# LayerNorm moments of six blocks from a second layout of x, and the order of sums, norms and the product with V

## The diff under test

For blocks 2 to 7 mean and variance come from a second copy of x with tokens on partitions (xNt), loaded in pieces of 128 x 1024 and cast to bf16. VectorE takes moments of each piece; a matmul of ones with a diagonal matrix spreads the 512 means, and another the 512 reciprocal deviations, over the partitions. The matmuls of ones with x and its squares, and the squares, stay for blocks 0 and 1 only. Buffers are shared for it: the pieces use the buffers of the values, of a rotation temporary and of the keys; that temporary moves to a PSUM bank, and the key norms alternate between two banks. In attention the sum over keys and the query norm come ahead of the product with V of their step, and the bound of a segment one step earlier.

```diff
+K_MOMENTS = ((), (), (0,), (1,), (2,), (3,), (4, 5), (6, 7))
+        nat = [vst[:, 0:1024], vst[:, 1024:2048], t2[:].bitcast(BF16), ko[:]]
 # GpSimd
+            def load_nat(u):
+                n, j, i = 2 + u // 16, (u % 16) // 4, u % 4
+                b = u % 2 + 2 * (u % 16 // 8)
+                if u % 16 == 0:
+                    e.wait_ge(st_v, 16 * 2 * (n - 1))
+                    e.wait_ge(dv_xn, 4 * n)
+                if u % 16 == 9:
+                    e.wait_ge(act_ksq, NKV * n)
+                    for k in range(2):
+                        e.wait_ge(st_k[k], 16 * 4 * n)
+                if u >= 2:
+                    e.wait_ge(dv_bn, 2 * (u - 1))
+                e.dma_start(out=nat[b], in_=xNt[n, j][:, i * 1024:(i + 1) * 1024]).then_inc(ld_nat[b], 16)
             for tb in range(2, NTB):
+                for u in range(16 * (tb - 2), 16 * (tb - 2) + 2):
+                    load_nat(u)
                 load_x(tb)
+                for u in range(16 * (tb - 2) + 2, 16 * (tb - 1)):
+                    load_nat(u)
 # VectorE
+            def moments(u):
+                j, i = u // 4, u % 4
+                b = u % 2 + 2 * (u % 16 // 8)
+                e.wait_ge(ld_nat[b], 16 * (4 * (u // 16) + u % 8 // 2 + 1))
+                if i == 0 and j:
+                    e.wait_ge(dv_mv, j)
+                for h in range(2):
+                    a = 6 * (2 * i + h)
+                    e.bn_stats(bnst[:, a:a + 6], nat[b][:, h * 512:(h + 1) * 512]).then_inc(dv_bn, 1)
+                if i == 3:
+                    e.wait_ge(dv_bn, 2 * (u + 1))
+                    e.bn_aggr(mv[:, 2 * (j % 4):2 * (j % 4) + 2],
+                              bnst[:].rearrange("p (n s) -> p n s", s=6)).then_inc(dv_mv, 1)
+            def normalise(n):
...
+                e.wait_ge(dv_mv, 4 * (n - 1))
...
+                e.tensor_tensor(kout[0].rearrange("p (j t) -> p j t", j=4), eye,
+                                m2[:, :, 0:1].to_broadcast([128, 4, 128]), ALU.mult).then_inc(dv_dg, 1)
+                e.wait_ge(act_rstd, n + 1)
+                e.tensor_tensor(kout[1].rearrange("p (j t) -> p j t", j=4), eye,
+                                rs[:].unsqueeze(2).to_broadcast([128, 4, 128]), ALU.mult).then_inc(dv_dg, 1)
...
+                for i, row in enumerate((m_sb, r_sb)):
+                    e.wait_ge(pe_mr, 2 * (n - 2) + i + 1)
+                    e.tensor_copy(row, Pv[i][:]).then_inc(dv_mr, 1)
...
             def kmax(i):
-                e.reduce_max(kn[:, i:i + 1], Mb[:], axis=AX.X).then_inc(dv_kn, 1)
+                e.reduce_max(kn[:, i:i + 1], (Mb, Qb)[i % 2][:], axis=AX.X).then_inc(dv_kn, 1)
             def keys(tb):
-                    e.tensor_mul(t2[0:64, :], K[64:128, :], sinb[64:128, :]).then_inc(dv_kt, 1)
+                    e.tensor_mul(Pv[1][0:64, :], K[64:128, :], sinb[64:128, :]).then_inc(dv_kt, 1)
...
                     if g > 1:
                         kmax(i - 2)
+                    if 1 <= tb and tb + 1 < NTB:
+                        for u in K_MOMENTS[g]:
+                            moments(16 * (tb - 1) + u)
             for tb in range(NTB):
-                stats(tb)
+                if tb < 2:
+                    stats(tb)
+                else:
+                    for u in range(8, 16):
+                        moments(16 * (tb - 2) + u)
+                    normalise(tb)
                 keys(tb)
 # ScalarE
+            def rstd_nat(n):
+                e.wait_ge(dv_mv, 4 * (n - 1))
+                e.activation(rs[:].unsqueeze(2), mv[:].rearrange("p (j s) -> p j s", s=2)[:, :, 1:2],
+                             AF.Ln, bias=EPS).then_inc(act_ln, 1)
...
             def value(tb, j):
...
+                if j == 0 and 1 <= tb and tb + 1 < NTB:
+                    e.wait_ge(dv_bn, 2 * (16 * (tb - 1) + 8))
             def values(tb):
...
-                    if with_stats and j == 4:
-                        rstd(tb + 1)
+                    if tb + 1 < NTB and j == 2:
+                        rstd_nat(tb + 1)
 # TensorE
             def knorm(i):
-                if i:
-                    e.wait_ge(dv_kn, i)
-                e.matmul(Mb[:], onec[:], stsq[i % 2], start=True, stop=True).then_inc(pe_kn, 1)
+                if i >= 2:
+                    e.wait_ge(dv_kn, i - 1)
+                e.matmul((Mb, Qb)[i % 2][:], onec[:], stsq[i % 2], start=True, stop=True).then_inc(pe_kn, 1)
+            def spread_stats(n):
+                e.wait_ge(dv_k, NKV * n)
+                for i in range(2):
+                    e.wait_ge(dv_dg, 2 * (n - 2) + i + 1)
+                    e.matmul(Pv[i][:], onec[:], kout[i], start=True, stop=True).then_inc(pe_mr, 1)
             def value(tb, j):
-                    if c in v_at(j) and v_at(j).index(c) < len(todo):
-                        stats(tb + 1, todo[v_at(j).index(c)])
+                    if j == 4 and c == 28 and 1 <= tb and tb + 1 < NTB:
+                        spread_stats(tb + 1)
...
-                weighted(k)
-                for q, c0, c1 in FILL[k]:
-                    qpiece(q, c0, c1)
                 if k in DENOM:
                     denom(DENOM[k], norms)
                     dens += 1
                 if k in NORM:
                     qnorm(NORM[k], dens)
                     norms += 1
+                weighted(k)
+                for q, c0, c1 in FILL[k]:
+                    qpiece(q, c0, c1)
```

More of the change, by code:

```diff
@@ L187, in build_program @@
     xTt = din("xTt", [NTB, 128, NCD * TW])
+    xNt = din("xNt", [NTB, 4, 128, D])
     xqt = din("xqt", [NSLOT, 128, NCD * TW])
@@ L267, in build_program @@
         idf = sb("idf", [128, 8], F32)
-        e8b = sb("e8b", [8, 128], BF16)
+        bnst = sb("bnst", [128, 48], F32)
+        mv = sb("mv", [128, 8], F32)
+        rs = sb("rs", [128, 4], F32)
         br_b = sb("br_b", [128, NKV], F32)
@@ L281, in build_program @@
         sct = X1[:, 15664:15728]
+        e8b = X1[0:8, 15744:15872]
+        nat = [vst[:, 0:1024], vst[:, 1024:2048], t2[:].bitcast(BF16), ko[:]]
         pS = [en(nc.psum_tensor("pSA", [128, 1024], F32)),
@@ L299, in build_program @@
         ld_wr = sem("ld_wr")
+        ld_e8 = sem("ld_e8")
+        ld_nat = [sem(f"ld_nat{i}") for i in range(4)]
+        pe_mr = sem("pe_mr")
+        dv_bn = sem("dv_bn")
+        dv_mv = sem("dv_mv")
+        dv_dg = sem("dv_dg")
+        dv_mr = sem("dv_mr")
         ld_bm = sem("ld_bm")
@@ L383, in build_program @@
             nc.const_aps.register(F32, val, cvt[:, i:i + 1])
-        NCONST = 16 * 6
+        NCONST = 16 * 5
         def fchunk(x, c):
@@ L409, in sync_prog @@
             e.dma_start(out=idf[:], in_=ident_f).then_inc(ld_const, 16)
-            e.dma_start(out=e8b[:], in_=E8).then_inc(ld_const, 16)
             e.dma_start(out=br_b[:], in_=br).then_inc(ld_const, 16)
@@ L473, in sync_prog @@
             e.wait_ge(pe_v, 8 * NTB)
+            e.dma_start(out=e8b, in_=E8).then_inc(ld_e8, 16)
             load_kv(0)
@@ new lines, in normalise @@
+            def normalise(n):
+                xb = XB[n % 2]
+                m2 = mv[:].rearrange("p (j s) -> p j s", s=2)
+                eye = idb[:].unsqueeze(1).to_broadcast([128, 4, 128])
+                e.wait_ge(dv_mv, 4 * (n - 1))
+                e.wait_ge(act_ksq, NKV * n)
+                for b in range(2):
+                    e.wait_ge(st_k[b], 16 * 4 * n)
+                e.tensor_tensor(kout[0].rearrange("p (j t) -> p j t", j=4), eye,
[3 more added lines that the diff above has]
+                                rs[:].unsqueeze(2).to_broadcast([128, 4, 128]), ALU.mult).then_inc(dv_dg, 1)
+                e.wait_ge(pe_kn, NKV * n)
+                for i, row in enumerate((m_sb, r_sb)):
+                    e.wait_ge(pe_mr, 2 * (n - 2) + i + 1)
+                    e.tensor_copy(row, Pv[i][:]).then_inc(dv_mr, 1)
+                for i in range(4):
+                    x4 = xb[:].rearrange("p (h c t) -> p h c t", h=2, c=NCD)[:, :, 8 * i:8 * (i + 1), :]
+                    e.wait_ge(ld_x[n % 2][i], 16 * (n // 2 + 1))
+                    if i == 0:
+                        e.wait_ge(dv_mr, 2 * (n - 1))
+                    e.tensor_tensor(x4, x4, spread(m_sb), ALU.subtract).then_inc(dv_sub, 1)
+                    e.wait_ge(dv_sub, 4 * n + i + 1)
+                    e.tensor_tensor(x4, x4, spread(r_sb), ALU.mult).then_inc(dv_xn, 1)
@@ L599, in keys @@
                     e.tensor_mul(t1[:], K, cosb).then_inc(dv_kt, 1)
-                    e.tensor_mul(t2[0:64, :], K[64:128, :], sinb[64:128, :]).then_inc(dv_kt, 1)
-                    e.tensor_mul(t2[64:128, :], K[0:64, :], sinb[0:64, :]).then_inc(dv_kt, 1)
+                    e.tensor_mul(Pv[1][0:64, :], K[64:128, :], sinb[64:128, :]).then_inc(dv_kt, 1)
+                    e.tensor_mul(Pv[1][64:128, :], K[0:64, :], sinb[0:64, :]).then_inc(dv_kt, 1)
                     e.wait_ge(dv_kt, 3 * (i + 1))
@@ L605, in keys @@
                         e.wait_ge(act_ksq, i - 1)
```

(32 more changed lines are left out.)

## What the kernel has to compute

```python
xn = (x - mean(x)) / sqrt(var(x) + 1e-5)          # x: (4, 4096, 4096)
q, k, v = xn @ Wq, xn @ Wk, xn @ Wv               # 32 query heads, 8 key/value heads of 128
q, k = rope(q), rope(k)
s = softmax(causal(q k^T / sqrt(128))) v          # float32 softmax
s = concat(s) @ Wo
scores = 8 * softmax(xn @ Wr^T + br)              # 8 routed low-rank terms, r = 16
g = silu(2 * einsum(xn @ A^T, B, scores))
return x + s * g
```

## Where the time went without the edit

| what | value |
|---|---|
| time, median of 3 runs | 4251.0 us (4239.0 to 4330.15) |
| profiled execution, its own time | 4222.6 us |
| span of the slowest core in it | 4221.1 us |
| TensorE matmuls busy | 4000.0 us, 95% |
| VectorE busy | 2229.8 us, 53% |
| ScalarE busy | 1813.7 us, 43% |
| chain that ended last, TensorE's share | 87% |

### One profiled run, no edit

One profiled execution on the slowest core, in us unless ns is written; L12 is line 12 of the kernel. 1 busy time (PEld: TensorE's weight loads), 2 busy tenths in 40 slices (PEclk: granted clock), 3 DMA queues, 4 the chain that ended last, 5 costly groups with the idle time before them and its releaser, 6 DMA issues.

```text
span 4221.1 us, 55773 instructions; the slowest of 8 cores (4197.6 to 4221.1 us)
## 1 busy us (share of the span) xinstructions
PE 4000.0 (95%) x17802; PEld 1763.9 (42%) x18140; DVE 2229.8 (53%) x2537; ACT 1813.7 (43%) x2172; POOL 81.7 (2%) x147
## 2 busy tenths in 40 slices
PE   6899999999999999999989999999999999999999
PEld 2344444444434444444433444444443444444444
DVE  3224333243248888888885888888884111111111
ACT  2221222212037777777764777777778300000000
POOL 1000000000000000000000000000000000000000
PEclk9999999999999999999999999999999999999999
DMA  9633321333422222222241222222221554444442
GB/s 173 115 75 78 78 55 38 78 83 75 142 56 59 46 67 62 57 61 46 61 135 45 46 56 56 51 56 56 56 56 48 202 128 109 115 110 108 115 112 68
DMA packets 95495, 340.89 MB, mean 81 GB/s; under 512 B 10096, under 2 KB 28656, under 8 KB 76528
## 3 DMA queue, kind: packets, MB, share of 16 engines
q0 software_dynamic: 24688, 153.17, 21.3%
q1 hardware_dynamic: 69376, 167.36, 12.1%
q10 hardware_dynamic: 1152, 16.78, 1.2%
HBM read 406.54 MB, written 83.89 MB: 116 GB/s over the span
## 4 chain that ended last, share of the span: by engine, by line
PE 87%; DMA 4%; DVE 4%; issue 3%; ACT 2%; DVEq 0%; ACTq 0%; SPq 0%
PE qbank L1001 20%; PE pSB L1178 10%; PE pSA L1178 10%; PE pSB L964 10%; PE pv L1051 10%; PE pSA L942 7%; PE pSA L1027 5%; PE pSB L1027 5%; DMA kfs<-ko 4%; ACT R L889 2%; PE pv L921 1%; PE mbank L1089 1%; PE pv L918 1%; DVE XB L726 1%; PE pSB L1001 1%
## 5 line engine op out<-in xcount | busy, mean ns | idle before, releaser
L726 DVE TENSOR_TENSOR XB<-XB,R 128x1024 f32<-128x1024 f32 (+1 forms) x788 | 964.0, 1223 | 188.1 <-ACT R L889 148.7
L1001 PE MATMUL qbank<-R,XB 128*128 128x512 bf16 x3840 | 978.4, 381 | 8.7
L889 ACT ACTIVATE R<-pSA,negB 128x1024 bf16<-128x1024 f32 x544 | 603.0, 1108 | 213.1 <-PE pSA L1027 163.8
L889 ACT ACTIVATE R<-pSB,negB 128x1024 bf16<-128x1024 f32 x544 | 603.2, 1109 | 205.7 <-PE pSB L1027 181.2
L1051 PE MATMUL pv<-R 128*128 128x512 bf16 x2148 | 653.1, 385 | 7.9 <-DVE R L710 5.2
L1001 PEld LDWEIGHTS qbank<-R,XB 128*128 128x128 bf16 x3840 | 370.2, 98 | 490.4 <-issue 66.2
L964 PE MATMUL pSB<-R,XB 128*128 128x512 bf16 x2001 | 482.2, 384 | 3.0 <-issue 0.7
L942 PE MATMUL pSA<-XB,R 128*128 128x512 bf16 x2048 | 463.1, 386 | 17.7 <-DVE XB L584 12.2
L1178 PE MATMUL pSB<-R,XB 128*128 128x512 bf16 x2007 | 450.0, 379 | 2.2
L1178 PE MATMUL pSA<-R,XB 128*128 128x512 bf16 x2007 | 450.0, 379 | 2.2
L1027 PE MATMUL pSA<-R 128*128 128x512 bf16 x1037 | 318.8, 385 | 50.2 <-ACT R L889 36.1
(11 more groups left out here) (109 smaller groups left out, 2640.7 us busy)
## 6 DMA issues: line engine op xcount, KB each, us to landing
XB<-Wq POOLq DMA_DIRECT2D x64, 1024.0 KB, 8.1
XB<-xTt POOLq DMA_DIRECT2D x32, 1024.0 KB, 29.5
XB<-Wo POOLq DMA_DIRECT2D x32, 1024.0 KB, 8.7
XB<-xqt SPq DMA_DIRECT2D x128, 256.0 KB, 2.9
yqT<-XB SPq DMA_DIRECT2D x128, 256.0 KB, 3.3
xnd<-XB ACTq DMA_DIRECT2D x8, 2048.0 KB, 9.6
R<-xnd SPq DMA_DIRECT2D x8, 2048.0 KB, 18.0
aod<-XB SPq DMA_DIRECT2D x32, 512.0 KB, 2.9
```

The lines of the kernel that those rows point to most:

```text
L726: e.tensor_tensor(dst, src, P, ALU.add).then_inc(dv_acc, 1)
L889: e.activation(PP[k % NB], pS[k % 2][:], AF.Exp, bias=negB[seg % 2][:, 0:1], scale=ISQ).then_inc(act_e, 1)
L1001: m = e.matmul(two(dst), ring[i % 4][:, c * 128:(c + 1) * 128], fchunk(XN[sl], c), start=(c == 0), stop=(c == NCD - 1))
```

## A guess before measuring

The prediction took TensorE to bound the kernel. Gains of 81 us (matmuls), 35 us (key norm waits) and 10 us (clock), less 10 us for late pieces, gave 116 us: 4135 us, range 4095 to 4190 us.

## Timing with the edit

Run time went down by 3.4%.

| | before | after |
|---|---|---|
| time | 4239.0 and 4251.0 us (4222.6 when profiled) | 4099.4 to 4102.1 us, 3 executions |
| ratio to before, 95% interval | 1 | 0.966 (0.9627 to 0.9693) |
| span of the slowest core, profiled | 4221.1 us | 4100.3 us |
| TensorE / VectorE / ScalarE busy | 4000.0 / 2229.8 / 1813.7 us | 3919.3 / 2355.0 / 1691.7 us |

The kernel is 3.4% faster, 144 us between the means of the executions that the ratio uses (4245.0 and 4100.7 us).

The account below looks back on a forecast made before the run.

Parts of the forecast that it names:

- 372 matmuls of 0.217 us that go from the values: Values of blocks 1 to 6: 62 fewer matmuls a block at 0.217 us each take 81 us off TensorE's path.
- key norms that no longer wait for the last maximum, with the lost clock: Key norms: two banks remove most of 45.2 us of waits, say 35 us, plus 10 us of lower clock.
- natural pieces that come late behind x: Loads behind x: some pieces come late, VectorE waits ahead of a rotation, TensorE for that; 10 us charged in all.
- attention: sums and norms ahead of the product with V: Attention: earlier ScalarE reciprocals may trim 36.1 us of exponential waits, sums wait for VectorE's last addition; together zero.
- The moments on VectorE: VectorE: 32 moment instructions a block at 0.685 us, 22 us a block, which by themselves fit.
- The way to a slower result: Sums stall TensorE (132 us) and late x pieces stall each block 15 us (90 us): 4347 us; over 2% slower, chance 0.05.
- The feared stalls of the sums: Attention, slower case: each of some 110 sums stalls TensorE for 1.2 us, a VectorE step behind, 132 us.

## Review

### Why the prediction was right

The forecast was 4135 us, 116 us less, with a range of 4095 to 4190 us; 4101 us was measured. Between the two profiled executions it is 120.5 us less; against the other two executions of the kernel before (4239.0 and 4251.0 us) it is 138 to 152 us less, and what the slower ones of that kernel lost isn't known. The main cause is that TensorE, which runs the values without a gap, has 62 matmuls fewer in each of six blocks: with 62 matmuls that nobody reads put back in each block, and nothing else changed, the first stage takes 1090.0 us instead of 1013.9 us, 76.1 us of the 109.0 us by which the change shortens it.

Term by term:

| what the forecast charged | forecast, us | measured alone, us |
|---|---|---|
| 372 matmuls of 0.217 us that go from the values | -81 | -76.1 |
| key norms that no longer wait for the last maximum, with the lost clock | -35 and -10 | -40.0 (-29.2 idle, -9.4 clock) |
| natural pieces that come late behind x | +10 | +12.5 |
| attention: sums and norms ahead of the product with V | 0 | -0.9, and -12.7 more with the bound a step earlier |

The first stage's terms add up to -103.6 us; 5.4 us of its 109.0 were not separated. The first queries are 1.3 us longer.

- **The matmuls.** The step held that in a stage where one engine works without a gap, a matmul is worth its pitch, the time from one start to the next: 156 matmuls in 34 us, 0.218 us each, which the forecast took as 0.217. Put back, they cost 0.205 us each; part of them took the place of 3.9 us of waits for the spreading of means and deviations. The Trainium skill ("TensorE: Matmul & The Clock Gate", "Wait — 56ns, not 53.3ns?") gives 215.7 ns from start to start for 512 columns at 2.4 GHz and 426.7 ns at 1.2 GHz; the trace agrees, with 138 recorded matmuls in 30 us of values, 0.217 us each, and with 427 ns in the median where the granted clock was 0.5.
- **The key norms.** The step held that most of the 45.2 us wait for VectorE's maximum is a wait for a bank, and that TensorE's clock falls after it (0.72 over 6 us). With the second bank alone, in the kernel before, the first stage went from 1122.9 to 1082.9 us. TensorE's idle time in the stage fell by 29.2 us and the cost of the lower clock by 9.4 us, both a little below their terms of 35 and 10 us, as a wait for ScalarE's square of the key stays (12.7 us on one core).
- **The moments on VectorE.** Estimated at 0.685 us an instruction from the maximum over the same shape; measured 0.68 us. They fit, as forecast: the matmuls that spread their results wait 2.7 us in the whole kernel.
- **The late pieces.** Forecast as an accepted charge, and it is: VectorE waits up to 9.5 us for one piece ahead of a rotation, and TensorE one rotation later. With the parts of x put between the first pieces, the kernel took 4087.8 to 4091.7 us against 4099.4 to 4102.1 us. The way to a slower result that the forecast named, every block stalled by 15 us, asked for far more: a rotation has the time of a whole key before TensorE needs its bank, and only about 2 us a block came through.
- **The attention.** This is the step that failed, though little hung on it. The forecast looked at the sums' new place, expected a gain through ScalarE's reciprocals and a loss through VectorE's additions, and set both to zero; it said nothing of the bound, which the change computes a step earlier. The sums' place alone is indeed worth 0.9 us (2102.9 to 2102.0 us of attention), although 64 us of ScalarE's waits vanish: TensorE's wait for exponentials stays at 55 us, so ScalarE had that time to spare. With the earlier bound as well the attention is 2089.3 us. At a segment's start ScalarE's first exponential waited for the new bound, 25.0 us in 14 waits; that is 0.4 us now, but the wait has moved rather than gone: a step earlier ScalarE waits 50.0 us for VectorE's part of the bound, where it was 17.5. What TensorE gains, as means over the cores, is the scores' wait for the last rotated query of a segment (9.0 us before, none now), 1.7 us of its waits for exponentials (55.5 to 53.8) and what the lower clock costs: 37.0 us before, 29.5 with this order alone, 33.8 in the change itself. The feared stalls of the sums came to some 6 us (18.6 to 24.8), and they are for the maximum of the query norm, not for the additions.

So the size was right for the right reasons in the first stage, with errors of some 5 us and less in each term. That the total of 116 us comes so near the 118.9 us of the stages is partly luck: the forecast gave the first stage 7 us too much, and 11.2 us of attention that weren't foreseen made up for it.

### What to carry to other kernels

Price work that goes from an engine without gaps at its pitch, and then look in the same stage for what else the change unties: here a second PSUM bank for a small matmul was worth 40.0 us, half as much as the 372 matmuls. Waits of an engine that has time to spare can vanish by the dozen of microseconds and bring nothing (64 us of ScalarE's here brought 0.9 us); ask of each wait whether the bounding engine idles behind it. A new load in an old queue comes behind whatever was issued before it, so order the queue by when each piece is needed.

### What the runs showed of the hardware

- The moments instruction on VectorE took 0.68 us for 128x512 in bf16 from SBUF, the same as a maximum over 128x512 in f32 from PSUM (0.685 us), and the aggregate of 8 such sets 0.37 us.
- The one bank for the key norms also made the cores differ: in three kernels with it the first stage ended within 20.7 to 22.3 us over the cores, with two banks and nothing else changed within 4.8 us. In the kernel after it is 14.4 us, and 6.8 us with x loaded between the pieces.
- Pieces of 256 KB of the second copy of x, cast by the load, landed 4.3 us after their issue in the median but up to 22.2 us behind the load of x; with x's parts between them the longest took 10.9 us on the same core. The Trainium skill ("DMA: Bandwidth & Descriptors", "Two DMAs through the same engine are not ordered") says that within one queue of a DMA engine descriptors start in order; the trace agrees, as in block 5 the last part of x landed at 715.2 us and piece 2, issued behind it, at 716.5 us.
